# Gate logits of attention B: one product per batch with the gate as the stationary operand

**Trace summary.** The page is one execution under the profiler, slowest core; times in us unless marked ns, Lnnn a source line. Parts: engine busy times, 40 slices in busy tenths (PEclk is TensorE's granted clock), DMA queues, the critical chain, the costliest instruction groups (busy, mean ns, idle before and its releaser), DMA issues. The chain is left out here.

```text
span 3397.3 us, 53162 instructions
## 1 busy us (share of the span) xinstructions
PE 3143.2 (93%) x18004; PEld 2518.7 (74%) x18004; DVE 2122.1 (62%) x3748; ACT 1373.4 (40%) x2525; POOL 1133.8 (33%) x1049
## 2 busy tenths in 40 slices
PE   6999979999999998598998988989879999999997
PEld 6887768888888887456555565555558888888886
DVE  5666647745455554668787687876857745555553
ACT  2333333334433442345364453544633333443342
POOL 2111100015777775202203123021110005777775
PEclk9999989999999999799999999999989999999999
DMA  2111032233545443324143242431432233445453
GB/s 75 62 48 51 25 118 77 91 118 75 109 95 117 97 99 63 91 77 124 62 125 92 79 130 62 129 103 59 124 118 85 88 116 86 97 95 116 97 115 47
DMA packets 246936, 309.01 MB, mean 91 GB/s; under 512 B 21056, under 2 KB 204864, under 8 KB 246848
## 3 DMA queue, kind: packets, MB, share of 16 engines
q1 hardware_dynamic: 197696, 240.72, 22.2%
q0 software_dynamic: 49152, 67.14, 11.9%
HBM read 173.57 MB, written 117.44 MB: 86 GB/s over the span
## 5 line engine op out<-in xcount | busy, mean ns | idle before, releaser
L1109 ACT ACTIVATE f_act_out<-f_bank_g 128x512 f32<-128x512 f32 x384 | 229.5, 598 | 909.0 <-PE f_bank_g L93 908.8
L1257 DVE TENSOR_TENSOR f_h<-f_bank_u,f_act_out 128x512 f32<-128x512 f32 x384 | 265.4, 691 | 382.7 <-ACT f_act_out L1109 176.2
L93 PE MATMUL f_bank_o<-f_w_high,f_h_high 128*128 128x256 f32 x1536 | 431.0, 281 | 5.9 <-DVE f_h_low L1262 5.9
L93 PE MATMUL f_bank_o<-f_w_low,f_h_high 128*128 128x256 f32 x1536 | 430.3, 280 | 0.0
L93 PE MATMUL f_bank_o<-f_w_high,f_h_low 128*128 128x256 f32 x1536 | 430.3, 280 | 0.0
L93 PE MATMUL f_bank_g<-f_xt_high,f_w_high 128*128 128x512 f32 x768 | 311.9, 406 | 14.1 <-DVE f_w_low L971 10.3
L1994 DVE TENSOR_REDUCE b_row_shift<-b_bank_s 128x1 f32<-128x1024 f32 x256 | 310.6, 1213 | 21.7 <-PE b_bank_s L1813 20.8
L1703 ACT ACTIVATE b_prob<-b_bank_s,b_row_shift 128x1024 f32<-128x1024 f32 x256 | 284.9, 1113 | 75.7 <-DVE b_row_shift L1994 75.2
L93 PE MATMUL f_bank_g<-f_xt_low,f_w_high 128*128 128x512 f32 x768 | 300.6, 391 | 0.0
L93 PE MATMUL f_bank_g<-f_xt_high,f_w_low 128*128 128x512 f32 x768 | 300.6, 391 | 0.0
L93 PE MATMUL f_bank_u<-f_xt_high,f_w_low 128*128 128x512 f32 x768 | 300.0, 391 | 0.0
(11 more groups left out here) (226 smaller groups left out, 6777.1 us busy)
## 6 DMA issues: line engine op xcount, KB each, us to landing
prob_blocks<-b_blocks_t SPq DMA_DIRECT2D x64, 512.0 KB, 2.7
b_prob_t<-prob_blocks SPq DMA_DIRECT2D x192, 128.0 KB, 2.9
f_tok<-xn SPq DMA_DIRECT2D x32, 512.0 KB, 4.4
f_res<-x SPq DMA_DIRECT2D x32, 512.0 KB, 3.9
f_raw<-in_L_ffn_Wg SPq DMA_DIRECT2D x32, 512.0 KB, 4.1
f_raw<-in_L_ffn_Wu SPq DMA_DIRECT2D x32, 512.0 KB, 5.7
f_raw<-in_L_ffn_Wd SPq DMA_DIRECT2D x32, 512.0 KB, 7.3
a_x<-in_x SPq DMA_DIRECT2D x8, 1024.0 KB, 5.5
```

Source lines behind the costliest of these rows:

```text
L93: ins = pe.matmul(out, a(k), b(k), start=(first and n == 0), stop=(last and n == total - 1))
L1109: act.activation(act_out[:, f % 2, :], g_bank[f % 2][:, :], ACT.Gelu).then_inc(gelu_done[f % 2], 1)
L1257: dve.tensor_tensor(h[:, f % 2, :], u_bank[f % 2][:, :], act_out[:, f % 2, :], ALU.mult)\
```

**Timings so far.**

| what | value |
| --- | --- |
| median of three runs | 3399.36 us (3398.20 to 3401.29) |
| profiled execution, its own time | 3399.31 us |
| its span in the trace | 3397.3 us |
| TensorE busy, share of the span | 93% |
| VectorE busy | 62% |
| ScalarE busy | 40% |
| GpSimd busy | 33% |
| ScalarE copies of turned tiles, attention B (56) | 21.5 us |
| TensorE gate products, attention B (224 records) | 34.6 us |

**Task.**

```python
x = x + attn_b(layernorm(x), Wq, bq, Wk, bk, Wv, bv, Wo, bo, freq)   # x: 8 x 1024 x 256
x = x + ffn(layernorm(x), gate_w, ...)                              # gate_w: 16 x 256

def ffn(hidden_states, gate_w, ...):
    logits = jnp.einsum('bsd,ed->bse', hidden_states, gate_w)
    scores = jax.nn.softmax(logits, axis=-1).transpose(0, 2, 1)
    topk_w, topk_idx = jax.lax.top_k(scores, cap)                    # cap = 128 tokens per expert
    ...
```

**Change tried.** The side tasks of steps 9 to 26 are laid out anew. The eight turns of 128 tokens come in steps 16 to 22 and 24, and ScalarE copies each turned tile over the normalised rows it came from (`xn2`), once the store of these rows to memory has ended. The logits come once a batch: in step 25, eight matmuls (2 halves of the features, 4 groups of 256 tokens) hold 32 columns of the gate (16 and 16 zeros) stationary and write group n to PSUM partitions 32n to 32n + 31. ScalarE copies the 128 x 256 result to the new tile `by_gate`, TensorE turns it back in step 27 with two transposes, and VectorE takes all logits in one copy. The first batch has no such tasks, and the last route behind the loop is as it was.

```diff
-        beside.update({g: ("route turn", t) for t, g in enumerate((9, 11, 13, 16, 18, 20, 22, 25))})
-        beside.update({g: ("logits", t) for t, g in enumerate((10, 12, 15, 17, 19, 21, 24, 26))})
+        beside.update({g: ("route turn", t) for t, g in enumerate((16, 17, 18, 19, 20, 21, 22, 24))})
+        beside.update({25: ("logits", 0), 27: ("logits", 1)})
...
+        by_gate = sb("by_gate", [P, D])
...
                 act.wait_ge(ring_b.full(key), ring_b.uses(key, i) + 1)
-                act.activation(f.xn2t[:, :, :], ring_b.view(key)[:, 0:D].rearrange("p (k t) -> p k t", k=KD), ACT.Copy)\
+                act.wait_ge(f.xn_stored, 16 * i)
+                act.activation(f.xn2[:, t, :].rearrange("p (k s) -> p k s", k=KD), ring_b.view(key)[:, 0:D].rearrange("p (k t) -> p k t", k=KD), ACT.Copy)\
                     .then_inc(ring_b.emptied(key), 1)
+
+            def gate_copy(i):
+                key = ("logits", 0)
+                act.wait_ge(ring_b.full(key), ring_b.uses(key, i) + 1)
+                act.activation(by_gate[:, :], ring_b.view(key)[:, 0:D], ACT.Copy).then_inc(ring_b.emptied(key), 1)
...
-            def route_logits(i, t):
-                key = ("logits", t)
-                pe.wait_ge(ring_b.emptied(key), ring_b.uses(key, i))
-                for k in range(KD):
-                    ins = pe.matmul(ring_b.view(key)[:, 0:E], f.xn2t[:, k, :], gate[:, k, :], start=(k == 0),
-                                    stop=(k == KD - 1))
+            def route_logits(i, back):
+
+                key = ("logits", back)
+                if back:
+                    pe.wait_ge(ring_b.emptied(("logits", 0)), ring_b.uses(("logits", 0), i) + 1)
+                    for c in range(KD):
+                        ins = pe.transpose(ring_b.view(key)[:, c * P:(c + 1) * P], by_gate[:, c * P:(c + 1) * P],
+                                           ident[:, :])
+                else:
+                    last = ("route turn", T - 1)
+                    pe.wait_ge(ring_b.emptied(last), ring_b.uses(last, i) + 1)
+                    pe.wait_ge(ring_b.emptied(key), ring_b.uses(key, i))
+                    for k in range(KD):
+                        for n in range(P // EW):
+                            ins = pe.matmul(ring_b.view(key)[n * EW:(n + 1) * EW, 0:D], gate[:, k, :],
+                                            f.xn2[:, KD * n:KD * (n + 1), k * P:(k + 1) * P], start=(k == 0), stop=(k == KD - 1))
                 ins.then_inc(ring_b.full(key), 1)
...
-            def logits(i, t):
-
-                key = ("logits", t)
+            def logits(i):
+
+                key = ("logits", 1)
                 dve.wait_ge(ring_b.full(key), ring_b.uses(key, i) + 1)
-                dve.tensor_copy(f.logits[:, t, :], ring_b.view(key)[:, 0:E]).then_inc(ring_b.emptied(key), 1)
+                dve.tensor_copy(f.logits[:, :, :].rearrange("p (n c) e -> p c n e", c=KD),
+                                ring_b.view(key)[:, 0:D].rearrange("p (c n e) -> p c n e", c=KD, e=EW)[:, :, :, 0:E])\
+                    .then_inc(ring_b.emptied(key), 1)
...
-        gate = ctx.enter_context(nc.sbuf_tensor("gate", [P, KD, E], F32))
+        gate = ctx.enter_context(nc.sbuf_tensor("gate", [P, KD, EW], F32))
...
-                sp.dma_start(gate[:, :, :], gate_t.rearrange("(k p) e -> p k e", p=P)).then_inc(const_loaded, 16)
-                sp.wait_ge(const_loaded, 32)
+                sp.dma_start(gate[:, :, 0:E], gate_t.rearrange("(k p) e -> p k e", p=P)).then_inc(const_loaded, 16)
+                sp.wait_ge(const_loaded, 48)
+
+            @block.gpsimd
+            def _(pool):
+                pool.memset(gate[:, :, E:EW], 0.0).then_inc(const_loaded, 16)
```

More of the change, by code:

```diff
@@ L26 @@
 E, F = 16, 512
+EW = 32
 CAP = S * 2 // E
@@ L129, in __init__ @@
         self.rstd2 = sb("rstd2", [P, T])
-        self.xn2t = sb("xn2t", [P, KD, P])
+        if not self.one_norm:
+            self.xn2t = sb("xn2t", [P, KD, P])
         self.logits = sb("logits", [P, T, E])
@@ L391, in pe_route_logits @@
         for k in range(KD):
-            ins = pe.matmul(self.lg, self.xn2t[:, k, :], self.gate[:, k, :], start=(k == 0), stop=(k == KD - 1))
+            ins = pe.matmul(self.lg, self.xn2t[:, k, :], self.gate[:, k, 0:E], start=(k == 0), stop=(k == KD - 1))
         ins.then_inc(self.logits_full, 1)
@@ L422, in pe_last_route @@
                     ins = pe.matmul(self.last_banks[h][:, t * E:(t + 1) * E], self.last_turned[:, h, t, k, :],
-                                    self.gate[:, k, :], start=(k == 0), stop=(k == KD - 1))
+                                    self.gate[:, k, 0:E], start=(k == 0), stop=(k == KD - 1))
             ins.then_inc(self.last_logits_full, 1)
@@ L1478, in attention_b @@
         beside = {2 * n: ("parts", *parts_order[3 + n]) for n in range(5)}
-        beside.update({g: ("route turn", t) for t, g in enumerate((9, 11, 13, 16, 18, 20, 22, 25))})
-        beside.update({g: ("logits", t) for t, g in enumerate((10, 12, 15, 17, 19, 21, 24, 26))})
+        beside.update({g: ("route turn", t) for t, g in enumerate((16, 17, 18, 19, 20, 21, 22, 24))})
+        beside.update({25: ("logits", 0), 27: ("logits", 1)})
         beside.update({g: ("share", u) for u, g in enumerate((14, 23, 32, 40))})
         beside.update({28 + t: ("out", t) for t in range(TH)})
-        assert len(beside) == 5 + 2 * T + UNITS + TH
+        assert len(beside) == 5 + T + 2 + UNITS + TH
         def divides(g):
@@ L1743, in side @@
                     route_turn(i, *at)
+                elif what == "logits" and at[0] == 0 and before:
+                    gate_copy(i)
             def batch(i, before, ahead):
@@ L2024, in share_out @@
                 dve.tensor_tensor(yt[:, u % 2, :], y_bank[:, :], share_t[:, :], ALU.mult).then_inc(y_emptied, 1)
-            def logits(i, t):
-                key = ("logits", t)
+            def logits(i):
+                key = ("logits", 1)
                 dve.wait_ge(ring_b.full(key), ring_b.uses(key, i) + 1)
-                dve.tensor_copy(f.logits[:, t, :], ring_b.view(key)[:, 0:E]).then_inc(ring_b.emptied(key), 1)
+                dve.tensor_copy(f.logits[:, :, :].rearrange("p (n c) e -> p c n e", c=KD),
+                                ring_b.view(key)[:, 0:D].rearrange("p (c n e) -> p c n e", c=KD, e=EW)[:, :, :, 0:E])\
+                    .then_inc(ring_b.emptied(key), 1)
             def softmax(i):
-                key = ("logits", T - 1)
+                key = ("logits", 1)
                 dve.wait_ge(ring_b.emptied(key), ring_b.uses(key, i) + 1)
@@ L2043, in side @@
                     f.dve_stats2(dve, i, *at)
-                elif what == "logits" and before:
-                    logits(i, *at)
+                elif what == "logits" and at[0] == 1 and before:
+                    logits(i)
             def last_outs(i):
@@ L2144, in _ @@
                     sp.dma_start(mask[:, :, :], causal).then_inc(const_loaded, 16)
-                    sp.wait_ge(const_loaded, 48)
+                    sp.wait_ge(const_loaded, 64)
             attention_a(nc, x, basis_t, w_va_t, b_va, w_oa_t, b_oa, batches(x1), batches(xn1),
```

**After the run.** New time over old: 0.9953, so close to no change.

The changed kernel takes 3384.17 us (median of five runs, 3381.84 to 3386.95) against 3399.36 us before. The ratio is 0.9953, with a 95% interval of 0.9939 to 0.9968: 15.2 us less. The prediction was 3384 us, between 3377 and 3396.

What follows compares the result with a forecast made beforehand. TensorE was taken to bound steps 9 to 27 of a batch; 3.8 - 1.2 - 0.3 = 2.3 us a batch, 16 us in seven, with perhaps 1 us lost on ScalarE, gave 3384 us, between 3377 and 3396.

Steps and rivals of the forecast that it cites:

- the exchange of operands: Gate logits, steps 9 to 27: gate held stationary in place of tokens, saving 2.3 us a batch, 16 us in seven.
- the product: Gate logits with the gate stationary: 0.9 us if four groups overlap, more if weight loads don't hide; put at 1.2 us.
- The strongest way to the other side: Gate product's four groups run serially, 3.4 us; ScalarE's store wait delays exponentials half a microsecond a batch: 3403 us; slower 0.07.
- a product with the tokens stationary: Each of eight gate products removed per batch takes TensorE 0.47 us from its start to the next task's, 3.8 us together.
- TensorE's work in these steps is time: Steps 9 to 27: TensorE is busy 59.09 of 60 us, so its work sets the time; other engines' copies don't.
- the sum: TensorE's work per batch: 3.8 us removed, 1.2 for the new product and 0.3 for the turn back added; net 2.3 us.
- ScalarE's wait for the store of the rows and its copies in consecutive steps: ScalarE's copies over the stored rows: expected to fit into its slack, with perhaps 1 us lost in all.

**Why the prediction was right, and where its steps were off.**

The main cause of the 15.2 us: the gate's logits take less of TensorE, which bounds attention B in most of the steps in which they are computed. Eight products of 128 tokens, each with two feature halves of the tokens as weights and 16 gate columns moving, cost TensorE about 0.47 us each. One product with the gate as weights costs 1.00 us for all tokens, because its four groups write to different 32 partitions and run at the same time. In a batch, the steps from 9 to 27 (a step computes the scores of one head for 128 queries) last 2.2 us less in the trace, in seven batches 15.2 us.

- The forecast put the gain on the exchange of operands (the gate held stationary in place of the tokens), and that held. With the whole new layout kept but the tokens stationary again, the kernel took 3408.5 us, 9 us more than before the change; in the one batch of it in which the clock did not fall, steps 9 to 27 took 58.68 us, against 58.6 before. So turning later, copying over the stored rows and one copy of all logits gain nothing that can be seen by themselves.
- It sized the product at 1.2 us, if the four groups overlap; it measured 1.00. The strongest way to the other side was that they run one after another, for 3.4 us, which would leave no gain. An added product with all groups written to the same 32 partitions cost 3.43 us a batch; so that price was right, and it is the overlap that keeps it away. The Trainium skill, "TensorE: Matmul & The Clock Gate", section "Part 3: Packing small matmuls — row/col tiling", says that matmuls at different tile positions of the array run concurrently, and gives 2.38 times for three column tiles in one case. The trace agrees: 3.43 to 1.00 us for four.
- It took 0.47 us for a product with the tokens stationary, though only 16 columns move. Sixteen such matmuls in a row, thirty-two records, took 3.60 us, 0.11 us a record, and their weight loads of 128 columns start 0.11 us apart as well. The Trainium skill, "TensorE: Matmul & The Clock Gate", section "LDWEIGHTS (loading the stationary operand)", says that the load's time follows the columns of the stationary operand and gives them over 1.2, in ns; an estimate from it is 107 ns for 128 columns. The trace agrees in the 0.11 us from load to load, not in the length of a load's record, which is 192 ns. The exchange makes that load 32 columns wide; its records last 110 ns.
- The step that failed: "TensorE's work in these steps is time" was said of steps 9 to 27 as a whole. A turn of 0.27 us left step 9 and a product of 0.47 us left step 10, and the two lasted 5.54 us before and 5.54 us after. In steps 9 and 10 after the change, TensorE waits for ScalarE's exponentials instead, and in step 10 ScalarE in its turn waits for VectorE's row peaks (timelines of TensorE, in brackets the idle time and what ended it, before the change and then after, with one line of ScalarE at the end):

```profile
1855.68 0.44 PE L1867 MATMUL b_bank_beside<-ident,b_xn 128*128 128x128 f32 x2 [0.42 <-DVE b_q_low L1984]
1855.97 0.50 PE L1812 MATMUL b_bank_s<-b_k_both,b_q_high 128*128 128x512 f32 x1
...
1858.10 0.62 PE L1875 MATMUL b_bank_beside<-gate,b_xn2t 128*128 128x16 f32 x4
1858.77 1.09 PE L1825 MATMUL b_bank_t<-ident,b_prob 128*128 128x128 f32 x8
```

```profile
1847.79 0.50 PE L1823 MATMUL b_bank_s<-b_k_both,b_q_high 128*128 128x512 f32 x1 [0.73 <-ACT b_prob L1706]
...
1850.59 1.09 PE L1836 MATMUL b_bank_t<-ident,b_prob 128*128 128x128 f32 x8 [0.60 <-ACT b_prob L1706]
...
1849.33 1.11 ACT L1706 ACTIVATE b_prob<-b_bank_s,b_row_shift 128x1024 f32<-128x1024 f32 x1 [1.59 <-DVE b_row_shift L2015]
```

  In these two steps ScalarE and VectorE set the pace; the values join TensorE's work only in step 10. The window of 60 us over all these steps, with TensorE busy for 59.09, hid it: TensorE was busy in these two because the side tasks filled the wait. This took 0.74 us a batch from the forecast, 5 us in all. Steps 11 to 15 gave 0.2 us less than the sum as well, in part because a turn that scores follow directly, as in step 13, takes 0.19 us and not 0.27.
- It was given back in three places that were not forecast. Steps 16 to 24 became 0.5 us shorter than by the sum. Of this, 0.3 us lies in step 18, where TensorE had waited 0.28 us ahead of the values, by the order of events for their bank (the profile names no releaser): VectorE frees this bank, and before the change it first waited 0.23 us for the logits of step 17 and copied them for 0.17. A copy called off the path was then on it; this is read from the traces and was not tried alone. The product was 0.2 us cheaper than put. And TensorE had also waited 0.2 us ahead of the values of step 26, a wait that is gone. So the sum of 2.3 us met 2.2 us by errors that cancel, and that the forecast lies within 1 us of the measured median is luck.
- ScalarE's wait for the store of the rows and its copies in consecutive steps were given about 1 us in all. The wait cost nothing: the 56 copies waited only for the turns.
- The forecast did not speak of the clock. The trace of the changed kernel is 18.3 us shorter than that before, 4.5 us of it by the granted clock at the ends of batches and in one stretch at a start, about 1.5 us each time. The kernel before, with sixteen transposes added ahead of attention B, showed one end of seven at the full clock and took as long as without them, 3399.8 us. So the clock blurs a single execution by some us. It does not make the gain: among executions with the same mean clock of 0.978, the changed kernel took 3383.0 to 3384.2 us and the kernel before 3395.6 to 3398.0, some 13 us apart. That the median moved by the same 15.2 us as the seven batches of the trace is in part chance.

**What to carry to other kernels.**

When few outputs meet many rows, make the small operand the stationary one and let its copies write to different PSUM partitions: here 1.0 us in place of 3.8 us, though the result must be turned back. Test the bound step by step, not over a window: a busy engine can be filling a wait, and work taken from such a step gives nothing, as in the two steps that lasted 5.54 us before and after. Work gathered into one place is not work saved: gathered without the exchange, the eight products took 3.6 us in place of 3.8, and with the clock's fall behind them the kernel was slower than before.

**What the runs showed that was not expected.**

- After sixteen matmuls of 16 moving columns in a row, with the tokens stationary (thirty-two records, 3.60 us, TensorE busy throughout by its records), the granted clock fell from 1.00 to 0.50, that is from 2.4 to 1.2 GHz, and stood there for the last 2.8 us of the next step. That step took about 4.5 us in six of the seven batches and 2.96 us, at 1.00, in the other. Spread over eight steps, as in the kernel before, the same matmuls had no such effect: these steps ran at 1.00. What tells that batch from the six stays open. The Trainium skill, "TensorE: Matmul & The Clock Gate", section "Part 1: The HAM clock gate (the "warmup" mystery)", says that the clock's ratio is set by how busy the engine has recently been; here it fell behind a stretch without a gap between the records.
- After the same idle time of 2.4 us near the end of a batch, in which it waits for VectorE, TensorE ran on at 1.2 GHz in some batches and at 2.4 GHz in others, for 1.5 us of difference, in otherwise equal records.
